# Relation layer of a four-layer graph network: the additions of a group's four tiles placed between join, typed one-hot, slope and product

**Profiler page.** One profiled execution on the slowest core, in us unless ns is written; L12 is line 12 of the kernel. 1 busy time (PEld: TensorE's weight loads), 2 busy tenths in 40 slices (PEclk: granted clock), 3 DMA queues, 4 the chain that ended last, 5 costly groups with the idle time before them and its releaser, 6 DMA issues. The chain is left out here.

```text
span 3133.9 us, 39454 instructions
## 1 busy us (share of the span) xinstructions
PE 2099.8 (67%) x9935; PEld 1693.8 (54%) x9935; DVE 1597.4 (51%) x4408; ACT 1174.3 (37%) x3329; POOL 1675.2 (53%) x1704
## 2 busy tenths in 40 slices
PE   5336777878765778788883356756778755555467
PEld 2235666766654667667662345555656433333267
DVE  4246777686751233423232334656687654445256
ACT  2245656565322223233231234444544322222144
POOL 3366656565203655555642666666646666666600
PEclk9655565555566889898895555555576676556579
DMA  6644434443103222222222444434432222222264
GB/s 227 219 140 129 128 110 134 119 129 108 43 9 87 69 68 79 66 81 65 80 67 65 124 120 119 119 118 124 121 101 68 77 72 75 69 72 71 66 235 143
DMA packets 244613, 322.43 MB, mean 103 GB/s; under 512 B 105346, under 2 KB 160931, under 8 KB 243045
## 3 DMA queue, kind: packets, MB, share of 16 engines
q0 software_dynamic: 66560, 163.90, 17.8%
q1 hardware_dynamic: 177797, 155.67, 16.1%
HBM read 257.60 MB, written 63.38 MB: 102 GB/s over the span
## 5 line engine op out<-in xcount | busy, mean ns | idle before, releaser
L1319 POOL DMA_INDIRECT e_gathered<-msg_src_table,src_idx x416 | 395.9, 952 | 428.8 <-issue 272.5
L696 POOL DMA_INDIRECT e_gathered<-rel_src_table,rel_idx x416 | 424.2, 1020 | 322.7 <-issue 265.2
L1868 POOL DMA_INDIRECT e_kv<-kv_table,src_idx x416 | 408.3, 981 | 285.2 <-issue 200.2
L1882 POOL DMA_INDIRECT rows_by_src<-e_kv,e_row x416 | 421.3, 1013 | 231.6 <-issue 199.4
L1956 PE MATMUL e_ps_q<-e_window,e_spread 64*128 64x128 f32 x1664 | 349.3, 377 | 140.1 <-ACT e_spread L2095 71.5
L1956 PEld LDWEIGHTS e_ps_q<-e_window,e_spread 64*128 64x128 f32 x1664 | 305.3, 274 | 215.2 <-issue 199.2
L2093 ACT ACTIVATE e_spread<-e_offsets,e_minus_lane 64x512 f32<-64x512 f32 x208 | 149.1, 717 | 571.3 <-remote 325.2
L754 PE MATMUL e_ps_r<-e_window,e_spread 64*128 64x128 f32 x832 | 204.5, 419 | 155.8 <-DMA e_window<-rel_dst_table 110.5
L1992 PE MATMUL e_ps_a<-e_onehot,e_weighted 128*128 128x128 f32 (+1 forms) x832 | 186.8, 397 | 142.5 <-DVE e_weighted L2241 99.1
L754 PEld LDWEIGHTS e_ps_r<-e_window,e_spread 64*128 64x128 f32 x832 | 175.8, 309 | 180.7 <-DMA e_window<-rel_dst_table 117.7
L1992 PEld LDWEIGHTS e_ps_a<-e_onehot,e_weighted 128*128 128x128 f32 x832 | 167.5, 299 | 166.6 <-DVE e_weighted L2241 113.6
(11 more groups left out here) (446 smaller groups left out, 4282.3 us busy)
## 6 DMA issues: line engine op xcount, KB each, us to landing
n_rows<-rows_by_src SPq DMA_DIRECT2D x26, 1032.0 KB
e_offsets<-group_offsets SPq DMA_DIRECT2D x208, 128.0 KB
e_keys<-tile_keys SPq DMA_DIRECT2D x104, 128.0 KB
e_window<-rel_dst_table SPq DMA_DIRECT2D x416, 32.0 KB
e_mixed<-in_edge_attr_dram SPq DMA_DIRECT2D x103, 128.0 KB
rel_src_table<-t_up SPq DMA_DIRECT2D x5, 2560.0 KB
e_gathered<-rel_src_table,rel_idx POOLq DMA_INDIRECT x416
e_gathered<-msg_src_table,src_idx POOLq DMA_INDIRECT x416
```

The costliest lines, as they stand in the source:

```text
L696: pool.indirect_dma_start(gathered[:, q % GS, j, :], None, rel_table, bass.IndirectOffsetOnAxis(ap=rel_idx[:, q * J + j:q * J + j + 1], ax ...
L1319: pool.indirect_dma_start(gathered[:, q % GS, j, :], None, msg_table, bass.IndirectOffsetOnAxis(ap=src_idx[:, q * J + j:q * J + j + 1], ax ...
L1868: pool.indirect_dma_start(kv[:, q % RING, j, :], None, kv_table, bass.IndirectOffsetOnAxis(ap=src_idx[:, q * J + j:q * J + j + 1], axis=0) ...
L1882: pool.indirect_dma_start(in_order, bass.IndirectOffsetOnAxis(ap=row[:, q // 2 % RS, q % 2 * J + j:q % 2 * J + j + 1], axis=0), kv[:, slot ...
```

**Timings so far.**

| | us |
|---|---|
| median of 3 runs | 3127.9 |
| the profiled execution's own time | 3135.82 |
| its span in the profile | 3133.9 |
| VectorE busy in the span | 1597.4 (51%) |
| ScalarE busy | 1174.3 (37%) |
| TensorE matmuls busy | 2099.8 (67%) |
| GpSimd busy | 1675.2 (53%) |
| first and last start of a join (L988), 104 of them | 118.2, 814.0 |

**Reference program.**

```python
rel_in = jnp.concatenate([node_features[src], node_features[tgt]], axis=1)
for r in range(R):                       # R = 4 edge types
    mask = edge_type == r
    rel_t = _lrelu(rel_in @ W_R[r] + b_R[r])
    Q = rel_t @ W_Q[r] + b_Q[r]
    K = rel_t @ W_K[r] + b_K[r]
    V = rel_t @ W_V[r] + b_V[r]
    e = _lrelu(jnp.concatenate([Q, K], axis=1) @ a_w + a_b)[:, 0]
    ...
    attn = ex / jnp.maximum(denom[tgt], 1e-16)          # softmax over a node's edges of type r
    h = h + jax.ops.segment_sum(V * attn[:, None], tgt, num_segments=num_nodes)
```

**Patch.**

`add` takes the tiles that it handles. In a turn the order on VectorE was join, additions of tiles 0 to 3, slope, product, typed one-hot; it becomes join, tile 0, typed one-hot, tile 1, slope, tile 2, product, tile 3. The reduction of the stray columns (`parts`) follows tile 3, as before.

```diff
-                def add(p, w, bases):
+                def add(p, w, bases, tiles):
                     at = nw * p + w
-                    dve.wait_ge(summed, at + 1)
-                    dve.nop(nofuse=True)
-                    for j in range(J):
+                    if tiles[0] == 0:
+                        dve.wait_ge(summed, at + 1)
+                        dve.nop(nofuse=True)
+                    for j in tiles:
                         to = bass.ds(bases[j] * R + w * NEAR_KEYS, NEAR_KEYS)
...
-                    if w == 0:
+                    if w == 0 and tiles[-1] == J - 1:
...
+                    sums = nw == 1 and 0 <= p - 1 < Q
                     if 0 <= t - 1 < Q:
                         join(t - 1)
-                    if nw == 1 and 0 <= p - 1 < Q:
-                        add_all(p - 1)
+                    if sums:
+                        bases = window_bases([dve.engine], p - 1)
+                        add(p - 1, 0, bases, [0])
+                    if nw == 1 and 0 <= p + 1 < Q:
+                        mark(p + 1, 0)
+                    if sums:
+                        add(p - 1, 0, bases, [1])
                     if 0 <= t - 1 < Q:
                         lean(t - 1)
+                    if sums:
+                        add(p - 1, 0, bases, [2])
+                    if 0 <= t - 1 < Q:
                         scale(t - 1)
-                    if nw == 1 and 0 <= p + 1 < Q:
-                        mark(p + 1, 0)
+                    if sums:
+                        add(p - 1, 0, bases, [3])
```

More of the change, by code:

```diff
@@ L1178, in add_all @@
                     for w in range(nw):
-                        if nw > 1:
-                            mark(p, w)
-                        add(p, w, bases)
+                        mark(p, w)
+                        add(p, w, bases, range(J))
                 dve.tensor_reduce(of_tile[:, :], ident[0:J * R, 0:J * R].rearrange("p (j r) -> p j r", r=R), AX.X, ALU.add).then_inc(tiles_told, 1)
```

**Outcome.** Slower: a run takes 1.4% more time than it did.

The change made the kernel slower: 3166.9 us, the median of 10 runs (3155.3 to 3168.6), against 3121.3 (3112.3 to 3131.9) of the kernel before, also 10 runs. The ratio is 1.0138, with a 95% interval of 1.0119 to 1.0156. The profiled execution took 3167.7 us.

What follows compares the result with a forecast made beforehand. VectorE and ScalarE share the turn, neither full; their 6.2 us loop lengthens turns held by VectorE. It took 0.65 us over 104 turns, +68 us, and predicted 3195 us without writing out the sum; 8 in 10 between 3138 and 3270.

Steps and rivals of the forecast that it cites:

- the delay feeds itself: Between VectorE and ScalarE: the product releases ScalarE's reductions, and the next node one-hot follows only after them; loop 6.2 us.
- the ring: ScalarE's first reduction to node one-hot, 3.69 us, then VectorE's typed one-hot, additions, slope, additions and product: together 6.2 us.
- turns held by something else: Turns held by DMA or TensorE absorb part of the delay; turns of about 4 us held by VectorE become 6.2.
- 0.65 us a turn, 68 us in all: Typed one-hot moved early, waiting for ScalarE's node one-hot: 0.65 us a turn over 104 turns, +68 us.
- The possible 229 us: Upper size of the early typed one-hot's delay on VectorE: 2.2 us a turn x 104 turns = 229 us.
- spreading the additions: VectorE's additions spread over the turn hide waits on each other: at most about 0.1 us per gap, 0.3 a turn.
- The strongest way to the other side: Gathers and windows pace most turns at 6 us or more, hiding the loop: about 3105 us; faster by over 0.5%: 0.09.

**Why the prediction was right, and by how much it was off.**

The change cost 1.4% (3166.9 us against 3121.3, ratio 1.0138, interval 1.0119 to 1.0156). The main cause is the new place of the typed one-hot. VectorE now asks for it behind one tile's additions, when ScalarE has not made the node one-hot that it needs, and stands there 189.3 us instead of 45.9 over the 104 typed one-hots, with slope and product held behind it. With the order of the change kept and ScalarE making that node one-hot one turn earlier, into a third buffer, the wait fell to 5.4 us and the whole loss went (0.9977 of the kernel before, 0.9954 to 0.9999). With only the typed one-hot put back behind the product and the additions left spread, the loss went too (0.9995, 0.9975 to 1.0016).

- That the delay feeds itself, since the product releases ScalarE's reductions and ScalarE makes the next node one-hot only behind them, held. The prediction put the ring together from rows of before at 6.2 us; in plain turns of the change it is 6.02 us, twice running, where plain turns before took 3.74. Of 83 distances from one typed one-hot to the next in turns that also make a product, 36 were shorter than 5.9 us before and one is in the change, while 33 lie within 5.97 to 6.06. The 6.2 came out 0.2 too long on VectorE's side, where single durations were added: from typed one-hot to first reduction the trace has 2.23 us, and the prediction's terms make 2.52. Two things were in it: neighbouring instructions on VectorE overlap (the slope ends at 545.86, the addition behind it starts at 545.79), and a tile's additions take 0.28 us of the queue there, not 0.35. ScalarE's side is 0.1 us longer than forecast, 3.79 instead of 3.69, nearly all of it the 0.09 us from the end of the node one-hot to the start of the typed one-hot, which the sum left out.
- That turns held by something else would absorb part of it held, but the size was too large: 0.65 us a turn, 68 us in all, was forecast, and the median moved by 45.5 us. This term is the one that was mis-sized, in both of its factors. The ring needs a turn with a product and a typed one-hot, and there are 84 of them, not 104. In the profiled executions these grew by 29.2 us, 0.35 a turn. By the starts of the joins before, 35 of the 84 turns were shorter than 6.02 us; lifting each of them to 6.02 and nothing else would add 54 us, an estimate, so a little under half was absorbed. The possible 229 us that the prediction put beside its term took all 104 turns for short ones. The trace shows the absorption: while the wait ahead of the typed one-hot grew by 143.4 us, that ahead of the join shrank by 60.8, and with it went 27.3 us of busy time and about 20 of small waits. The measured time lies within the range of 3138 to 3270.
- That spreading the additions saves VectorE about 0.3 us a turn held for VectorE: 3.40 us from join to join instead of 3.74 where nothing blocks, and 27.9 us less busy time over the span. That the size came out as forecast was in part luck: the prediction gave 0.1 us to each of three gaps between tiles, which came to 0.07 to 0.08 each, and the other 0.11 us came from parting slope and product, which it didn't count (0.71 us from start to start before, 508.11 to 508.82, and 0.60 from the slope to the addition behind it in the change, 545.19 to 545.79). That the shorter turn saves time in the kernel did not hold. With the additions spread and the typed one-hot at its old place the kernel came out at 0.9995 of before. It took the node one-hot made a turn ahead in both orders to see where the saving goes: VectorE was busy 27.6 us less in the order of the change, and stood 42.3 us more ahead of the join, of which some 14 us may be that execution's own, as it was that much longer than the other. Those waits end with gathered rows, with TensorE's sums and with work that the profile doesn't name. That those are paced by engines which VectorE's shorter turn doesn't speed up is argued from this, not tested.
- What VectorE does between typed one-hot and product lengthens the ring. With tiles 1 to 3 added in a row between the typed one-hot and the slope, the ring was 6.70 us instead of 6.02, and the kernel took 1.0251 of before (1.0215 to 1.0286) instead of 1.0138.
- The strongest way to the other side that the prediction gave, 3105 us, was that gathers and windows pace most turns at 6 us or more, so that the ring fits inside. Most turns were that long, 49 of 84, and it failed all the same, because the other 35 were shorter, 17 of them 4.4 us or less: in these VectorE catches up after a long wait, and a ring of 6 us takes that catching up away. The joins' wait for TensorE's sums, of which it hoped to win a part, did fall, but only from 30.3 us to 24.1.
- A rival that the prediction didn't name was that TensorE gets its accumulator back late, as the last tile's additions stand behind the product. The profile puts 52.6 us of TensorE's idle time down to them, against 3.8 before. Two runs speak against it as the cause: with the last tile left behind the product and only the typed one-hot put back, the kernel lost nothing, though 25.4 us of these waits stayed, and with all tiles ahead of slope and product, behind the early typed one-hot, it lost 2.5%. With the order of the change and the node one-hot a turn ahead they fell to 15.1 us, so most of them followed from the wait for the node one-hot.

Left open: 7.2 of the 34.1 us by which the relation layer grew come behind the last join (91.5 us from it to the last typed one-hot before, 98.7 after), where no product is made and so this ring can't run. They too go with the early typed one-hot's wait: 99.7 us with tiles 1 to 3 in a row behind it, 92.3 with the typed one-hot put back behind the product, 84.4 with the order of the change and the node one-hot a turn ahead. Which step lengthens that stretch was not tested.

**What to carry to other kernels.**

Before an instruction is moved forward on an in-order engine, find out when its latest input is made, and by what that maker waits: if the maker's wait ends with an instruction that now stands behind the moved one, the two engines form a ring, and its length, not the sum of either engine's work, becomes the shortest turn. Count the turns in which every member of the ring is at work: only there can it cost. Add the ring up from the rows and compare it with the shortest turns, not with the mean turn, since it is the catching up after a long wait that it takes away. If the early place is wanted, one more buffer and a producer that runs a turn ahead opens the ring; here that took the loss away (0.9977 of the kernel before), and it gained nothing that can be told apart from the old order with the same early node one-hot (0.9983). Shortening the work of an engine that then waits for others is not a gain.

**What the runs showed of the hardware.**

VectorE's short additions, and slope and product, take less of its queue when they alternate than in a row. In a plain turn of the kernel before, a tile's two additions start 0.35 us after those of the tile before (506.66 and 507.01); in the change the product starts 0.28 us after the tile's first addition (545.79, 546.07). The product, which reads what the slope writes, started 0.71 us after it when it stood right behind it (508.11, 508.82), and took 694 ns in the mean; in the change the addition behind the slope starts after 0.60 us, and the product takes 674 ns. In all a plain turn is 0.34 us shorter than 3.74: about two thirds of it come from the additions, one third from slope and product.

An addition over 64 columns takes 0.20 to 0.22 us and the product over 512 columns 0.67 us: an eighth of the columns is a third of the time. The Trainium skill, "VectorE: DVE Perf Modes", section "The TRN2 errata — SBUF-src ops pay a fixed extra latency per instruction", says of operations that read SBUF that many small tiles each pay a latency that one large tile pays once. These durations agree with a fixed part in each instruction, though the addition is not the page's pure case, as one of its inputs lies in PSUM.
